# Expert registers and waits in mid-tile, inner layer in two parts, f16 pairs as expert rows

**Trace summary.** One profiled execution on the slowest core, in us unless ns is written; L12 is line 12 of the kernel. 1 busy time (PEld: TensorE's weight loads), 2 busy tenths in 40 slices (PEclk: granted clock), 3 DMA queues, 4 the chain that ended last, 5 costly groups with the idle time before them and its releaser, 6 DMA issues.

```text
span 1291.6 us, 29242 instructions
## 1 busy us (share of the span) xinstructions
PE 937.3 (73%) x7711; PEld 761.1 (59%) x7712; DVE 701.2 (54%) x1714; ACT 404.0 (31%) x1010; POOL 577.9 (45%) x539
## 2 busy tenths in 40 slices
PE   0799347776666988988873591107999999999993
PEld 0588235555444877777762481106777777777782
DVE  5776444333333655555544948885555555555551
ACT  1232330000000322222220360384444444544541
POOL 0000477777777777777772000402333434334321
PEclk9999669888888999989996555557999999999997
DMA  9100523333333333333334940001233323233224
GB/s 233 41 0 0 159 87 104 102 106 102 106 102 102 109 110 114 110 113 111 117 104 155 377 168 0 16 0 39 54 57 61 56 54 57 56 58 61 53 42 124
DMA packets 81912, 116.75 MB, mean 90 GB/s; under 512 B 24134, under 2 KB 64157, under 8 KB 81822
## 3 DMA queue, kind: packets, MB, share of 16 engines
q0 software_dynamic: 30720, 69.24, 21.2%
q1 hardware_dynamic: 50560, 46.74, 11.8%
q10 hardware_dynamic: 606, 0.45, 0.2%
HBM read 99.09 MB, written 20.50 MB: 93 GB/s over the span
## 4 chain that ended last, share of the span: by engine, by line
PE 39%; POOL 27%; issue 16%; DVE 9%; ACT 3%; DMA 2%; SPq 1%; POOLq 1%; DVEq 0%; ACTq 0%
POOL wall L511 27%; PE bank L1005 14%; PE bank L1018 12%; PE bank L803 2%; PE bank L810 2%; PE bank L985 2%; PE bank L972 2%; DVE wall L1248 1%; PE bank L790 1%; ACT wall L653 1%; DMA wall<-h_table,idx_s 1%; PE bank L973 1%; DVE xn L1522 1%; PE bank L964 1%; ACT x2T L651 1%
## 5 line engine op out<-in xcount | busy, mean ns | idle before, releaser
L511 POOL DMA_INDIRECT wall<-h_table,idx_s x416 | 416.7, 1002 | 250.4 <-issue 124.3
L1005 PE MATMUL bank<-acc,wall 128*128 128x128 f16 x2688 | 340.5, 223 | 0.2
L1018 PE MATMUL bank<-wall,acc 128*128 x1344 | 325.6, 278 | 2.7 <-DVE acc L1572 2.1
L877 PE MATMUL bank<-wall 128*128 (+1 forms) x832 | 238.2, 450 | 105.4 <-POOLq L515 85.9
L877 PEld LDWEIGHTS bank<-wall 128*128 128x128 f32 x832 | 185.4, 228 | 153.6 <-issue 109.9
L1005 PEld LDWEIGHTS bank<-acc,wall 128*128 x2688 | 226.4, 98 | 49.6 <-issue 1.3
L555 POOL DMA_INDIRECT y_sum<-acc,dest_i x56 | 89.5, 1598 | 229.0 <-DVE acc L1581 192.3
L743 ACT ACTIVATE acc<-bank,acc 128x128 f32<-128x128 f32 x448 | 121.6, 383 | 184.9 <-PE bank L1005 184.9
L548 POOL DMA_INDIRECT xn<-x_rows,take_i x56 | 69.8, 1247 | 200.7 <-DVE take_i L1541 185.2
L1018 PEld LDWEIGHTS bank<-wall,acc 128*128 128x128 f16 x1344 | 130.5, 97 | 5.8 <-issue 3.2
L1237 DVE COPY idx_s<-wall (+1 forms) x48 | 8.8, 184 | 185.8 <-PE bank L877 185.8
(11 more groups left out here) (310 smaller groups left out, 1278.3 us busy)
## 6 DMA issues: line engine op xcount, KB each, us to landing
wall<-in_L_ffn_W SPq DMA_DIRECT2D x16, 1024.0 KB, 12.8
acc<-in_L_ffn_b SPq DMA_DIRECT2D x56, 128.0 KB, 3.1
wall<-h_table,idx_s POOLq DMA_INDIRECT x416
h_table<-acc SPq DMA_DIRECT2D x5, 640.0 KB, 6.0
y_sum<-xn SPq DMA_DIRECT2D x5, 640.0 KB, 8.5
x_rows<-acc SPq DMA_DIRECT2D x5, 640.0 KB, 4.0
out_x<-y_sum SPq DMA_DIRECT2D x1, 3125.0 KB, 12.4
xtile<-in_x SPq DMA_DIRECT2D x24, 128.0 KB
```

Of the source, the lines that this page charges most:

```text
L511: g.indirect_dma_start(ring[:, slot * GT + j, :], None, table, bass.IndirectOffsetOnAxis(ap=idx_s[:, slot, j:j + 1].bitcast(U32), axis=0)) ...
L877: ins = mm(bank[0][:, 0:D], hot[h][:, j, :], ring[:, g % SLOTS * GT + (h * half + j), :], start=(h == 0 and j == 0), stop=(h == 1 and j == ...
L1005: ins = mm(bank[2 * a + m // 4][:, m % 4 * P:(m % 4 + 1) * P], pairs[:, e, c:c + P, wh], xeT[a][xh][:, k * P:(k + 1) * P], start=(n == 1), ...
L1018: ins = mm(bank[4 + a][:, 0:D], h_pair[a][xh][:, m * P:(m + 1) * P], pairs[:, e, c:c + D, wh], start=(n == 1), stop=(n == KH * len(PARTS)))
```

**Old kernel.**

| | before |
| --- | --- |
| median of 3 runs | 1294.14 us (1291.4 to 1294.2) |
| profiled execution | 1293.47 us |
| its span | 1291.6 us |
| granted TensorE clock, mean | 0.865 |
| busy: PE / DVE / ACT / POOL | 937.3 / 701.2 / 404.0 / 577.9 us |
| expert stage | from 874.63 us to the end |

**Reference program.**

```python
N = 3125; D, E, H, TOP_K = 256, 8, 1024, 2
probs = softmax(xt @ Wr + br)
top_p, top_idx = top_k(probs, TOP_K)
weights = top_p / top_p.sum(-1)
xn = (xt - mu) * rsqrt(var + LN_EPS)                    # xt is the normalized row itself
xe = xn[None] * ln_g[:, None, :] + ln_b[:, None, :]     # per expert
h = gelu(einsum('end,edh->enh', xe, W1) + b1)
y = einsum('enh,ehd->end', h, W2) + b2
out = (weights * y[top_idx]).sum(over the two experts)  # added to x
```

**Patch.** Rows for the experts are stored as an f16 high part, made by ScalarE, and an f16 low part, which VectorE makes from the same row and the high part (`third_low`); the bytes of a row stay the same. TensorE turns a gathered tile by four f16 products with an identity, in place of two f32 transposes. They are issued in mid-tile, after the 12th up product, and the expert number of the next tile is loaded into one of four registers in mid-tile too. The inner layer's completion, gelu, high part and low part are signalled in two halves, and TensorE waits for the first half near the end of the tile before and for the second in mid-tile.

```diff
@@ -85,7 +85,7 @@
 
     table = nc.dram_tensor("h_table", (T * P, D), F32).ap()
 
-    x3rows = nc.dram_tensor("x3_rows", (T * P, D), F32).ap()
+    x3rows = nc.dram_tensor("x3_rows", (T * P, 2 * D), F16).ap()
 
     ysum = nc.dram_tensor("y_sum", (T * P + P, D), F32).ap()
 
@@ -152,6 +152,7 @@
         bqa = room(D)
 
         ident = sb("ident", [P, P])
+        ident_h = sb("ident_h", [P, P], F16)
         iota_i = room(P).bitcast(I32)
         iotap_i = sb("iotap_i", [P, 1], I32)
         iota_f = sb("iota_f", [P, P])
@@ -248,7 +249,7 @@
         gcol = late(2 * K)
 
 
-        routed = acc[:, 0:T, :]
+        routed = acc[:, 0:T, :].rearrange("p t d -> p (t d)").bitcast(F16).rearrange("p (t h d) -> p t h d", t=T, h=2)
 
         xn_flat = xn[:, :, :].rearrange("p t d -> p (t d)")
         TJ = TOPK * T
@@ -280,7 +281,7 @@
         iota_h = spare(P // 2).bitcast(F16)
         tok_f = spare(W)
         c3[0] = 0
-        xe = [spare(D) for _ in range(RING)]
+        xe = [spare(D).bitcast(F16).rearrange("p (h d) -> p h d", h=2) for _ in range(RING)]
 
         bank = [ctx.enter_context(nc.psum_tensor(f"bank{i}", [P, 512], F32)) for i in range(8)]
         w1e = wall[:, :].rearrange("p (e c) -> p e c", e=E)
@@ -381,6 +382,7 @@
         lg_ready = sem("lg_ready")
         scale3_ready = sem("scale3_ready")
         x3_ready = sem("x3_ready")
+        x3_hi = sem("x3_hi")
         rt_dve = sem("routing_dve")
         rt_act = sem("routing_act")
         rt_pe = sem("routing_pe")
@@ -464,7 +466,7 @@
                 sp.wait_ge(var_ready, NC + 4 + 2 * c)
                 sp.dma_start(ysum[rows, :].rearrange("(t p) d -> p t d", p=P), xn[:, tiles, :]).then_inc(base_stored, 16)
                 sp.wait_ge(x3_ready, c + 1)
-                sp.dma_start(x3rows[rows, :].rearrange("(t p) d -> p t d", p=P), routed[:, tiles, :]).then_inc(rows_stored, 16)
+                sp.dma_start(x3rows[rows, :].rearrange("(t p) (h d) -> p t h d", p=P, h=2), routed[:, tiles, :, :]).then_inc(rows_stored, 16)
             sp.dma_start(ysum[T * P:T * P + P, :], xn[:, 0, :]).then_inc(base_stored, 16)
 
             def load_bias(w):
@@ -545,7 +547,7 @@
             def take_rows(w, a):
 
                 held(pool, passed, slot_index, w + 1)
-                g.indirect_dma_start(xe[a], None, x3rows,
+                g.indirect_dma_start(xe[a].rearrange("p h d -> p (h d)"), None, x3rows,
                                      bass.IndirectOffsetOnAxis(ap=take_i[:, a:a + 1].bitcast(U32), axis=0)).then_inc(xe_in[a], 16)
 
             def add_rows(w, a):
@@ -719,8 +721,8 @@
                 act.wait_ge(scale3_ready, c + 1)
                 for u in range(CHUNK):
                     t = c * CHUNK + u
-                    ins = s.activation(routed[:, t, 0:D], x2s[:, u, :], ACT.Copy, scale=scale3[:, t:t + 1])
-                ins.then_inc(x3_ready, 1)
+                    ins = s.activation(routed[:, t, 0, :], x2s[:, u, :], ACT.Copy, scale=scale3[:, t:t + 1])
+                ins.then_inc(x3_hi, 1)
             copy_logits(NC - 1)
             act.wait_ge(rt_dve, 1)
             s.activation(pr[:, :, :], lg[:, :, :], ACT.Exp).then_inc(rt_act, 1)
@@ -737,15 +739,19 @@
                 e = act.value_load(tile_e[0:1, bass.ds(w, 1)], min_val=0, max_val=E - 1)
                 s.activation(bcol, b1_cols[:, e, :], ACT.Copy).then_inc(act_step, 1)
                 held(act, passed, act_step, w + 1)
-                held(act, passed, up_done, w + AHEAD + 1)
-                held(act, passed, hidden_lo, w + 1)
-                for m in range(KH):
-                    ins = s.activation(h_f[a][:, m * P:(m + 1) * P], bank[2 * a + m // 4][:, m % 4 * P:(m % 4 + 1) * P], ACT.Gelu,
-                                       bias=bcol[:, m:m + 1], scale=1.0 / UP)
-                ins.then_inc(activated, 1)
-                held(act, passed, activated, w + AHEAD + 1)
-                held(act, passed, down_done, w + 1)
-                s.activation(h_pair[a][0], h_f[a], ACT.Copy).then_inc(hidden_hi, 1)
+                half = KH // 2
+                for h in range(2):
+                    cols = slice(h * half * P, (h + 1) * half * P)
+                    held(act, passed, up_done, 2 * w + (2 * AHEAD + 1 + h))
+                    held(act, passed, hidden_lo, 2 * w + (1 + h))
+                    for m in range(h * half, (h + 1) * half):
+                        ins = s.activation(h_f[a][:, m * P:(m + 1) * P], bank[2 * a + h][:, m % 4 * P:(m % 4 + 1) * P], ACT.Gelu,
+                                           bias=bcol[:, m:m + 1], scale=1.0 / UP)
+                    ins.then_inc(activated, 1)
+                    if h == 0:
+                        held(act, passed, down_done, w + 1)
+                    held(act, passed, activated, 2 * w + (2 * AHEAD + 1 + h))
+                    s.activation(h_pair[a][0][:, cols], h_f[a][:, cols], ACT.Copy).then_inc(hidden_hi, 1)
 
             for w in range(2):
                 activate(w, w)
@@ -982,7 +988,8 @@
 
                 held(pe, passed, xe_in[a], 16 * turn + 16)
                 for k in range(K):
-                    ins = t_.transpose(bank[6][:, k * P:(k + 1) * P], xe[a][:, k * P:(k + 1) * P], ident[:, :])
+                    for h in range(2):
+                        ins = mm(bank[6][:, k * P:(k + 1) * P], xe[a][:, h, k * P:(k + 1) * P], ident_h[:, :], start=(h == 0), stop=(h == 1))
                 ins.then_inc(xe_transposed, 1)
 
             for c in range(NC):
@@ -1004,7 +1011,7 @@
                             c = k * H + m * P
                             ins = mm(bank[2 * a + m // 4][:, m % 4 * P:(m % 4 + 1) * P], pairs[:, e, c:c + P, wh],
                                      xeT[a][xh][:, k * P:(k + 1) * P], start=(n == 1), stop=(n == K * len(PARTS)))
-                            if m == KH - 1 and n == K * len(PARTS):
+                            if m % (KH // 2) == KH // 2 - 1 and n == K * len(PARTS):
                                 ins.then_inc(up_done, 1)
                             yield
 
@@ -1021,35 +1028,42 @@
                             ins.then_inc(down_done, 1)
                         yield
 
-            def expert_of(w):
-                return pe.value_load(tile_e[0:1, bass.ds(w, 1)], min_val=0, max_val=E - 1)
-
-            def experts_of(w, n):
-
-                return nc.values_load_multi_w_load_instructions(tile_e[0:1, bass.ds(w, n)], engines=[mybir.EngineType.PE],
-                                                                min_val=0, max_val=E - 1, skip_runtime_bounds_check_because="a sum of seven comparisons lies in 0 to 7")[1]
-
-            def hold_down(w):
-                held(pe, passed, hidden_lo, w + AHEAD + 1)
-                held(pe, passed, y_ready, w + 1)
-
-            def hold_all(w):
-
-
-                held(pe, passed, hidden_lo, w + 1)
-
-            def up_and_down(w, a, e_down, e_up):
-
+            expert_reg = [pe.alloc_register(f"expert{r}") for r in range(RING)]
+
+            def load_expert(w, r):
+                pe.reg_load(expert_reg[r], tile_e[0:1, bass.ds(w, 1)])
+
+            def expert_of(r):
+                return pe.snap(expert_reg[r], min_val=0, max_val=E - 1)
+
+            def first_half(w):
+
+                held(pe, passed, hidden_lo, 2 * w + 1)
+
+            def second_half(w):
+
+                held(pe, passed, hidden_lo, 2 * w + 2)
+
+            def alone(steps):
+                for _ in steps:
+                    pass
+
+            def up_and_down(w, a, r, turn, transposes, loads, holds):
+
+                e_up, e_down = expert_of(r), expert_of((r - AHEAD) % RING)
                 down = down_steps(w - AHEAD, a, e_down)
                 for n, _ in enumerate(up_steps(w, a, e_up)):
                     if n % 2:
                         next(down)
-                for _ in down:
-                    pass
-
-            def alone(steps):
-                for _ in steps:
-                    pass
+                    if n == 11 and transposes:
+                        transpose_rows(turn, (r + 1) % RING)
+                    if n == 23:
+                        second_half(w)
+                    if n == 31 and loads:
+                        load_expert(w + 1, (r + 1) % RING)
+                    if n == 43 and holds:
+                        first_half(w + 1)
+                alone(down)
 
             pe.wait_ge(split_even, PAIRS)
             pe.wait_ge(split_odd, PAIRS)
@@ -1057,22 +1071,20 @@
             for w in range(AHEAD):
                 pe.wait_ge(xeT_ready, w + 1)
                 transpose_rows(0, w + 1)
+                load_expert(w, w)
                 alone(up_steps(w, w, expert_of(w)))
+            load_expert(AHEAD, AHEAD)
+            first_half(AHEAD)
             with pe.Fori(0, (W - 4) // UNROLL) as i:
-                experts = experts_of(UNROLL * i, UNROLL + AHEAD)
                 for u in range(UNROLL):
-                    hold_all(UNROLL * i + (AHEAD + u))
```

(39 more changed lines are left out.)

**Estimate beforehand.** The prediction took the normalized-row stage (VectorE and TensorE following each other closely) and the TensorE-bound expert stage to set the end: 1294 + 20 - 17 = 1297 us, range 1282 to 1313.

**Effect.** Slower: a run takes 3.5% more time than it did.

| | before | after |
| --- | --- | --- |
| median | 1293.31 us | 1337.30 us |
| lowest to highest, 4 runs each | 1291.4 to 1294.2 | 1336.34 to 1340.07 |
| ratio, 95% interval | | 1.0346 [1.0324, 1.0367] |
| span of the profiled execution | 1291.6 us | 1334.6 us |
| granted TensorE clock in the expert stage | 0.99 | 0.99 |

The change makes the kernel 44 us slower. In the span, 43.0 us, the loss stands in two pieces: the expert stage begins 16.9 us later and lasts 25.4 us longer; what follows it is 0.7 us longer. The clock has no part in it.

The account below looks back on a forecast made before the run.

Parts of the forecast that it names:

- expert stage: 54 tiles, bound by TensorE: each tile falls from 6.92 to 6.6 us, 17 us won in all.
- router stage: Making normalized rows in five chunks: VectorE waits for ScalarE, then makes low parts; 20 us lost.
- as exposed as before: Expert stage: mid-tile waits and loads stay exposed as before the change; kernel takes 1312 us; no chance of its own.
- the 0.87 us of a tile: Expert stage: part of the 6.92 us tile distance beyond its 72 products, taken as transposes, waits and register loads.

**Why the prediction was wrong.**

The change costs 44 us, because in the router stage VectorE now waits for ScalarE (16.7 us), and because in the expert stage TensorE stands still in mid-tile for four register loads in place of one (14.9 us) and for one register-valued wait more (13.2 us). Each was measured by putting that part alone back into the changed kernel, which took 1337.3 us: with f32 rows it took 1320.6 us, with one load at the turn of the four-tile loop 1322.4 us, with one wait for both halves 1324.1 us. With all three back it took 1292.2 us against 1292.8 us of the kernel before.

The forecast was 1297 us: 20 us lost in the router stage and 17 us won in the expert stage.

- **The router stage: right in mechanism, a little too large.** It was said that VectorE waits about 3.3 us for ScalarE's high parts and then works 2 us on the low parts of each of four chunks. The trace shows 3.20 and 2.07 us, and each next chunk starts 5.4 us later than it did. But only three of the four delays count. The last chunk has no graph branch of its own between the fourth low part and its scales; its rows were ready 3.4 us before TensorE took them up (759.76 and 763.15 us), and are still 1.7 us ahead after the change (777.34 and 779.05 us). The stage after it starts 16.9 us later, and not 20 us.

- **The expert stage: the step that failed.** It was said that waits and loads moved into mid-tile leave 0.2 us of a tile exposed, so that the tile falls from 6.92 to 6.6 us. The tile rose to 7.49 us. The 0.2 us came from no row, and nothing of the load and the two waits is hidden in mid-tile: a load of one number parts two products by 0.59 us and not 0.12, each of the two waits by about 0.36 us. Together they take 0.95 us of a tile, and the turn of the loop 0.11 us more, where 0.59 us was lost at a tile's start before. Over 54 tiles 0.57 us would make 31 us; the stage grew by 25.4 us, as its first three distances hardly grew (22.2 and 22.4 us together) and its end after the last transposes became shorter (21.4 and 17.8 us). The case "as exposed as before" was put at 1312 us, though 1294 + 20 with an unchanged tile is already 1314; it, too, left out that the change adds loads and a wait.

- **Satisfied waits.** The forecast gave a wait in mid-tile next to no price of its own. The trace shows one where the data is early: the low part of a tile was finished 4.0 to 4.9 us before its second half was waited for, and the stop is there in every tile. The run with one more, always satisfied wait in each tile of the kernel before took 1300.8 us against 1293.7 us, 0.13 us a tile. The run that merged the two waits of the changed kernel into one, at a stricter place, was 13.2 us faster.

- **Loads.** The forecast counted the load at the turn of the loop among the 0.87 us of a tile that the change would mostly hide. That load fetches six numbers with one instruction and costs 0.89 us in four tiles; the change has four loads, 0.47 us each, 1.88 us. Registers alone, in the kernel before, took 1309.3 us against 1292.8 us.

- **What sets the tile's pace.** The forecast took 6.05 us of a tile as the time of its 72 products. TensorE's sequencer, which works off the instructions on registers, semaphores and branches, has 48 register instructions for the products' weights in a tile, 0.128 us apart on average: 6.1 us, the same stretch. A load or a wait in mid-tile joins that row, and the tile grows by what it takes. That this row sets the pace is read from the traces; no run took the 48 instructions away.

The hiding that was hoped for is what a queue between sequencer and engine would give. The Trainium skill, "Advanced Engine Details and Errata", section "Sequencer and Instruction Queues", says that other engine instructions can be read and queued while a control instruction executes, and gives TensorE a queue of 64. By that rule alone a load between two products would be covered by the products queued ahead. The trace of this case does not show it: the load costs 0.47 us in every tile, and it does so too in the kernel before with registers alone, where 48 products without a wait stand ahead of it. The sequencer comes to the load at most 0.05 us after the last product ahead of it has started, so none that is still to start is left to cover it. The load's own record is 0.30 to 0.46 us long, 0.31 us in the median. The Trainium skill, "DMA: Bandwidth & Descriptors", section "Latency and other measured facts", puts the floor of a tensor_load at about 600 ns; the trace does not agree, as each of the 34 loads seen took less, and the measurement decides.

What the four f16 products cost was overrated: they were put in at 4/72 of those 6.05 us, 0.34 us, and take 0.22 us, no more than the two f32 transposes whose place they take (0.25 us). With f32 rows and the two transposes back the tile stayed at 7.49 us.

**What to carry to other kernels.**

In a stream of short products whose addresses come from registers, count register loads and register-valued waits as TensorE time, wherever they stand: here 0.47 us for a load, 0.12 us for a wait that had long been satisfied, and about 0.24 us where its value had to be computed ahead of it. Moving them from a tile's edge to its middle hid nothing; making fewer of them (one load for several tiles, one wait for several halves) did help. Look at the sequencer's own instructions before you call such a stage bound by its products. And when work is given to an engine that runs in its own order, look for what it must wait for at that place: the 2 us of low parts cost 5.4 us, because VectorE first waited 3.2 us for ScalarE.

**What the runs showed of the hardware that was not expected.**

- A load of six numbers into registers cost TensorE 0.89 us (its instruction 0.82 us), a load of one 0.47 us (0.31 us): the number of loads counts for more than that of values.
- A satisfied wait against a register's value stopped TensorE for 0.12 us where the value had been used before, and for 0.21 to 0.28 us in the two waits that have one more sequencer instruction, for the value, ahead of them. The wait ahead of the transposes cost 0.07 to 0.11 us with such an instruction and nothing without it.
- With weight addresses in registers, TensorE's sequencer ran 48 register instructions a tile, 0.124 us apart in most cases, and met the load at most 0.05 us after the last product ahead of it had started.
- Four f16 products of 128x128 took 0.22 us from the first start to the next product, two f32 transposes of 128x128 0.25 us.
